# Autocorrelation stage: swapped copies written by ScalarE, residual added by a product with the identity

## The diff under test

ScalarE reads each bank of k, and of v, three times: it copies the whole, and then each half of the partitions into the other half of the second copy. The products with the exchanged matrices are gone. The residual xr becomes the first operand of y's accumulation, multiplied by an identity; ScalarE then copies y over xr, and VectorE's addition is gone. v's four copies are all written before wT's.

```diff
@@ -1785,8 +1785,9 @@
 TOPLAGS = 9
 
 
-KF, KS, VE, VES, VO, VOS, WE, WO, INV, INVS, INV_E, INV_ES, INV_O, INV_OS = range(14)
-MATRICES = 14
+KF, VE, VO, WE, WO, INV, INVS, INV_E, INV_ES, INV_O, INV_OS, SAME = range(12)
+MATRICES = 12
+C_HALF = P // 2
 
 
 def autocorrelation(nc, x_in, x_out, ctx_in, dft, eye):
@@ -1835,8 +1836,8 @@
         y_ready = [sem(f"y_ready{p}") for p in range(2)]
 
 
-        ahead = ["k0", "k1", "q"]
-        rest = ["v0", "v1", "v2", "wT", "v3", "w0", "w1"]
+        ahead = ["k", "q"]
+        rest = ["v0", "v1", "wT", "w0", "w1"]
         pairs = itertools.cycle([(0, 1), (2, 3), (4, 5), (6, 7)])
         before = [(name, next(pairs)) for name in ahead + ["corr"]]
         body = [((p, name), next(pairs)) for p in range(2) for name in ahead + rest + ["corr", "y"]]
@@ -1909,14 +1910,6 @@
                         nc.vector.tensor_tensor(prod[:, 0, t], PS[:, bank, :], kf[:, 0, t], ALU.mult)
                         nc.vector.tensor_tensor(prod[:, 1, t], PS[:, bank, :], kf[:, 1, t], ALU.mult).then_inc(free[bank], 1)
                     v.drain().then_inc(prod_ready, 1)
-
-                def add(b, it, p, last):
-                    v.wait_ge(x_tile[p].full, x_tile[p].turn(it))
-                    for i, (bank, turn) in enumerate(at("y", it, p, last)):
-                        v.wait_ge(full[bank], turn)
-                        part = xr[:, p, i * BANK:(i + 1) * BANK]
-                        nc.vector.tensor_tensor(part, part, PS[:, bank, :], ALU.add).then_inc(free[bank], 1)
-                    v.drain().then_inc(y_ready[p], 1)
 
                 def top_first(b, p):
 
@@ -1972,10 +1965,6 @@
 
                 def step(b, it, p, last):
                     top_first(b, p)
-                    if p == 1:
-                        add(b - 1, it, 0, last)
-                    elif not is_first(b):
-                        add(b - 1, it - 1, 1, False)
                     top_rest(b, p)
                     if not (last and p == 1):
                         product(b + 1, it, p, last)
@@ -1985,7 +1974,6 @@
                     weighted(b, it, p, last)
 
                 each_batch(v, step)
-                add(BATCHES - 1, PAIRS - 1, 1, True)
 
             @block.scalar
             def _(act):
@@ -1995,12 +1983,24 @@
                         last = nc.scalar.activation(out[:, j * BANK:(j + 1) * BANK], PS[:, bank, :], ACT.Copy)
                         last.then_inc(free[bank], 1)
 
+                def both_orders(where, plain, crossed):
+
+                    for j, (bank, turn) in enumerate(where):
+                        t = slice(j * BANK, (j + 1) * BANK)
+                        act.wait_ge(full[bank], turn)
+                        nc.scalar.activation(plain[:, t], PS[:, bank, :], ACT.Copy)
+                        nc.scalar.activation(crossed[C_HALF:P, t], PS[0:C_HALF, bank, :], ACT.Copy)
+                        nc.scalar.activation(crossed[0:C_HALF, t], PS[C_HALF:P, bank, :], ACT.Copy).then_inc(free[bank], 1)
+
                 def keys(b, it, p, last):
                     if not is_first(b):
                         act.wait_ge(prod_ready, b)
-                    for i in range(2):
-                        evacuate(at(f"k{i}", it, p, last), kf[:, i, :])
+                    both_orders(at("k", it, p, last), kf[:, 0, :], kf[:, 1, :])
                     act.drain().then_inc(kf_ready, 1)
+
+                def outputs(it, p, last):
+                    evacuate(at("y", it, p, last), xr[:, p, :])
+                    act.drain().then_inc(y_ready[p], 1)
 
                 def lags(b, slot, it, p, last):
 
@@ -2018,22 +2018,26 @@
 
                 def step(b, it, p, last):
                     more = not (last and p == 1)
+                    if p == 1:
+                        outputs(it, 0, last)
+                    elif not is_first(b):
+                        outputs(it - 1, 1, False)
                     if more:
                         keys(b + 1, it, p, last)
                     if not is_first(b):
                         act.wait_ge(wprod_ready, b)
-                    for i in range(3):
-                        evacuate(at(f"v{i}", it, p, last), vf[:, i, :])
+                    for i in range(2):
+                        both_orders(at(f"v{i}", it, p, last), vf[:, 2 * i, :], vf[:, 2 * i + 1, :])
+                    act.drain().then_inc(vf_ready, 1)
                     if not is_first(b):
                         act.wait_ge(wT_read, b)
                     evacuate(at("wT", it, p, last), wT[:, :])
                     act.drain().then_inc(wT_ready, 1)
-                    evacuate(at("v3", it, p, last), vf[:, 3, :])
-                    act.drain().then_inc(vf_ready, 1)
                     if more:
                         lags(b + 1, 1 - p, it, p, last)
 
                 each_batch(act, step)
+                outputs(PAIRS - 1, 1, True)
 
             @block.tensor
             def _(pe):
@@ -2051,8 +2055,7 @@
                 def keys(own, slot, it, p, last):
 
                     pe.wait_ge(kv_tile[slot].full, kv_tile[slot].turn(own))
-                    for i in range(2):
-                        transform(at(f"k{i}", it, p, last), [KF + i], [kv[:, slot, :]])
+                    transform(at("k", it, p, last), [KF], [kv[:, slot, :]])
                     pe.wait_ge(norm.ready[slot], own + 1)
                     transform(at("q", it, p, last), [KF], [norm.xn[:, slot, :]])
                     pe.drain().then_inc(norm.landed[slot].free, 16)
@@ -2076,25 +2079,26 @@
                     more = not (last and p == 1)
                     if more:
                         keys(it + p, 1 - p, it, p, last)
-                    for i in range(3):
+                    for i in range(2):
                         transform(at(f"v{i}", it, p, last), [VE + i], [kv[:, p, :]])
+                    pe.drain().then_inc(kv_tile[p].free, 16)
                     pe.wait_ge(w_ready, b + 1)
                     for j, (bank, turn) in enumerate(at("wT", it, p, last)):
                         pe.wait_ge(free[bank], turn)
                         for c in range(4 * j, 4 * j + 4):
                             done = nc.tensor.transpose(PS[:, bank, (c % 4) * P:(c % 4 + 1) * P], left[:, p, c, :], ident[:, :])
                         done.then_inc(full[bank], 1)
-                    transform(at("v3", it, p, last), [VE + 3], [kv[:, p, :]])
-                    pe.drain().then_inc(kv_tile[p].free, 16)
-                    pe.nop().then_inc(w_read, 1)
+                    pe.drain().then_inc(w_read, 1)
                     pe.wait_ge(wT_ready, b + 1)
                     for i in range(2):
                         transform(at(f"w{i}", it, p, last), [WE + i], [wT[:, :]])
                     pe.drain().then_inc(wT_read, 1)
                     if more:
                         lags(b + 1, it, p, last)
+                    pe.wait_ge(x_tile[p].full, x_tile[p].turn(it))
                     pe.wait_ge(wprod_ready, b + 1)
-                    transform(at("y", it, p, last), [INV_E, INV_ES, INV_O, INV_OS], [wprod[:, i, :] for i in range(4)])
+                    transform(at("y", it, p, last), [SAME, INV_E, INV_ES, INV_O, INV_OS],
+                              [xr[:, p, :]] + [wprod[:, i, :] for i in range(4)])
                     pe.drain().then_inc(wprod_read, 1)
 
                 each_batch(pe, step)
@@ -2327,10 +2331,10 @@
     def forward(size, freqs, ends, pad):
 
         re, im = spectrum(size, freqs, pad)
-        plain, swapped = np.concatenate([re, im], 1), np.concatenate([im, re], 1)
+        plain = np.concatenate([re, im], 1)
         if ends:
             plain[:, half] = spectrum(size, [size // 2], pad)[0][:, 0]
-        return plain, swapped
+        return plain
 
     def inverse(size, freqs, ends, sign):
 
@@ -2344,9 +2348,10 @@
         return same, crossed
 
     g = np.arange(half)
-    mats = [*forward(P, g, True, False), *forward(2 * P, 2 * g, True, True), *forward(2 * P, 2 * g + 1, False, True),
-            forward(2 * P, 2 * g, True, False)[0], forward(2 * P, 2 * g + 1, False, False)[0],
-            *inverse(P, g, True, -1.0), *inverse(2 * P, 2 * g, True, 1.0), *inverse(2 * P, 2 * g + 1, False, 1.0)]
+    mats = [forward(P, g, True, False), forward(2 * P, 2 * g, True, True), forward(2 * P, 2 * g + 1, False, True),
+            forward(2 * P, 2 * g, True, False), forward(2 * P, 2 * g + 1, False, False),
+            *inverse(P, g, True, -1.0), *inverse(2 * P, 2 * g, True, 1.0), *inverse(2 * P, 2 * g + 1, False, 1.0),
+            np.eye(P)]
     return np.stack(mats, 1).astype(np.float32)
 
 
```

## The computation

```python
def _autocorrelation(Q, K, V):          # Q = layernorm(x), K = V = ctx_4096
    q, k, v = heads of Q, K, V, as [B, H, L, d]           # L = 128
    qf = jnp.fft.fft(q, axis=2)
    kf = jnp.fft.fft(k, axis=2)
    corr = jnp.fft.ifft(qf * jnp.conj(kf), axis=2).real
    topk = int(C * np.log(L))                             # C = 2: 9 lags
    w, idx = jax.lax.top_k(corr.transpose(0, 1, 3, 2), topk)
    w = jax.nn.softmax(w, axis=-1)
    pos = jnp.arange(L)[:, None]
    out = jnp.zeros_like(v)
    for i in range(topk):
        g = jnp.minimum(idx[:, :, None, :, i] + pos, L - 1)
        out = out + w[:, :, None, :, i] * jnp.take_along_axis(v, g, axis=2)
    return out.transpose(0, 2, 1, 3).reshape(B, L, D)

x = x + _autocorrelation(_layernorm(x), ctx_4096, ctx_4096)
```

## Where the time went without the edit

| | |
|---|---|
| median of 3 runs | 5257.74 us (5241.1 to 5263.06) |
| the profiled execution | 5257.58 us, span 5255.8 us |
| PE busy in the span | 4771.7 us (91%) |
| DVE, ACT busy | 2434.1 us (46%), 1925.3 us (37%) |
| mean granted TensorE clock | 0.96 |
| first and last product of the stage start | 4401.5 us, 4888.1 us |

### One profiled run, no edit

How to read it: one execution, slowest core, us unless ns; L and a number is a source line. 1 busy time by engine, 2 the same in 40 slices (tenths; PEclk the granted TensorE clock), 3 DMA queues, 4 the chain that set the end, 5 groups by cost and what they waited for, 6 DMA issues and landing times. The chain is left out here.

```text
span 5255.8 us, 61343 instructions
## 1 busy us (share of the span) xinstructions
PE 4771.7 (91%) x21074; PEld 2751.1 (52%) x21074; DVE 2434.1 (46%) x5625; ACT 1925.3 (37%) x3619; POOL 106.3 (2%) x142
## 2 busy tenths in 40 slices
PE   8999999978887879998949999999999998999798
PEld 5555555645555544444635655656565553444344
DVE  3333333334444422221596648484764833777322
ACT  2222222236666610000475546363544612343000
POOL 0000000000000000000000000000000000000111
PEclk9999999889898989999979999999999999999999
DMA  2000000011111031112314444544444442111221
GB/s 106 24 24 24 24 24 24 16 52 50 41 49 42 33 111 48 40 48 112 148 69 171 146 169 146 187 149 162 161 152 165 143 164 93 69 68 64 105 74 66
DMA packets 104101, 467.82 MB, mean 89 GB/s; under 512 B 10834, under 2 KB 12755, under 8 KB 87507
## 3 DMA queue, kind: packets, MB, share of 16 engines
q1 hardware_dynamic: 103890, 465.00, 24.8%
HBM read 414.63 MB, written 50.33 MB: 88 GB/s over the span
## 5 line engine op out<-in xcount | busy, mean ns | idle before, releaser
L1750 PE MATMUL g_ps<-g_ring,g_xT 128*128 128x344 f32 x2048 | 600.8, 453 | 66.3 <-DVE g_s L1562 66.3
L1766 PE MATMUL g_ps<-g_ring,g_sT 128*128 128x512 f32 (+1 forms) x1408 | 610.0, 593 | 0.6
L1710 PE MATMUL g_ps<-g_ring,g_xT 128*128 128x344 f32 x2048 | 598.6, 455 | 8.5 <-DMA g_ring<-in_w_gate 7.8
L1750 PEld LDWEIGHTS g_ps<-g_ring,g_xT 128*128 128x128 f32 x2048 | 387.4, 190 | 264.6 <-issue 68.7
L1710 PEld LDWEIGHTS g_ps<-g_ring,g_xT 128*128 128x128 f32 x2048 | 390.8, 191 | 217.1 <-issue 15.9
L1628 ACT ACTIVATE g_spare_act<-g_high,g_small 128x1504 bf16<-128x1504 uint16 x256 | 394.2, 1540 | 205.6 <-DVE g_small L1528 122.9
L1766 PEld LDWEIGHTS g_ps<-g_ring,g_sT 128*128 128x128 f32 (+1 forms) x1408 | 265.6, 190 | 332.2 <-issue 330.6
L1628 ACT ACTIVATE g_spare_act<-g_low,g_small 128x1504 bf16<-128x1504 uint16 x256 | 394.3, 1541 | 118.9 <-DVE g_small L1528 105.5
L547 ACT ACTIVATE a_probs<-a_ps,a_nmax 128x128 f32<-128x128 f32 x512 | 180.9, 365 | 603.1 <-DVE a_nmax L459 601.9
L1501 DVE TENSOR_SCALAR_CACHE_REDUCE g_spare<-g_low,g_small 128x1248 uint16<-128x1248 uint16 x256 | 377.0, 1510 | 18.1 <-issue 5.6
L588 PE MATMUL a_ps<-a_wqkv,a_xT 128*128 128x512 f32 x768 | 369.1, 627 | 17.1 <-ACTq L522 12.2
(11 more groups left out here) (228 smaller groups left out, 6113.3 us busy)
## 6 DMA issues: line engine op xcount, KB each, us to landing
g_ring<-in_w_gate SPq DMA_DIRECT2D x64, 1376.0 KB, 6.3
g_ring<-in_w_up SPq DMA_DIRECT2D x64, 1376.0 KB, 5.9
g_ring<-in_w_down SPq DMA_DIRECT2D x80, 1024.0 KB, 5.0
a_xn<-in_x SPq DMA_DIRECT2D x16, 512.0 KB, 4.6
a_xt<-in_x SPq DMA_DIRECT2D x16, 512.0 KB, 4.6
x<-a_xt SPq DMA_DIRECT2D x16, 512.0 KB, 2.6
w_xn<-x SPq DMA_DIRECT2D x16, 512.0 KB, 4.1
w_cpad<-in_ctx SPq DMA_DIRECT2D x16, 512.0 KB, 3.6
```

What stands on the lines that cost most here:

```text
L1710: last = nc.tensor.matmul(PS[:, 4 + n % 4, 0:WIDE], xT[:, 2 * half + p, c, :], ring[:, b % RING, c * WIDE:(c + 1) * WIDE], start=(c == 0), ...
L1750: last = nc.tensor.matmul(PS[:, 4 + n % 4, 0:WIDE], xT[:, 2 * half + p, c, :], ring[:, b % RING, c * WIDE:(c + 1) * WIDE], start=(c == 0), ...
L1766: last = nc.tensor.matmul(PS[:, 2 * p + h, :], sT[0:q, p, c, :], ring[0:q, g % RING, col:col + BANK], start=(c == 0), stop=(c == len(IC) - 1))
```

## Forecast, written ahead of the run

TensorE was taken to set the pace; its net gain of 3.4 us per batch would be waited away behind wT, the period staying near 29.9 us, with only some 3 us saved at the ends: 5254 us, range 5230 to 5282.

## On the chip

Run time went up by 1.2%.

| | before | after |
|---|---|---|
| median | 5250.24 us (4 runs, 5241.1 to 5263.06) | 5313.78 us (4 runs, 5304.82 to 5320.84) |
| ratio | | 1.0122 (95% interval 1.0103 to 1.0141) |
| profiled execution, span | 5257.58 us, 5255.8 us | 5319.72 us, 5317.8 us |

The change makes the kernel 63.5 us slower. In the profiled executions all of it lies in this stage: from its first product to the start of the last row of y it took 4888.1 - 4401.5 = 486.6 us before and 4949.1 - 4399.0 = 550.1 us after, 63.5 us more.

What follows compares the result with a forecast made beforehand.

Steps and rivals of the forecast that it cites:

- What bounds the stage, and what is removed: TensorE sets the pace; six products per batch go, two come, net 3.4 us of 29.9; VectorE's additions bound nothing.
- Where the gain goes: On ScalarE wT stands behind all of v's writes; TensorE waits away its gain, some 3.5 us per batch.
- The price of a half-tile write: On ScalarE, a half-tile write costs 0.48 us back to back, like a whole one; v's twelve take 5.9 us.
- the dearer writes: ScalarE's chained half writes cost 0.60 us each, wT 1.4 us later per batch: about 5278 us; over 0.5% slower: 0.16.
- The clock: TensorE's product times are taken at full granted clock; a dip enters only on the slower side, near 5290 us.
- a dip behind the new waits: TensorE's granted clock dips after the new waits, on top of dearer writes: near 5290 us; over 0.5% slower: 0.16.
- both rivals: Half writes on ScalarE without overlap, about 5278 us, and TensorE's clock dip, near 5290; over 0.5% slower: 0.16.

## Afterwards

### Why the prediction was wrong

The forecast was about 5254 us, no change, with a range up to 5282. The measured 5313.78 us lies above it, 63.5 us more than the 5250.24 us before. The main cause of the outcome: in ScalarE's order the copy of wT, the transposed weights of the lags, stands behind the twelve writes of v, so TensorE, which has 3.4 us per batch less to do, waits 4.8 us in each for wT, and while it idles its granted clock falls, so that the w products (of the constant matrices with wT) behind the wait take 6.3 us instead of 3.7. With wT transposed and copied between v's two results in place of behind both, and the work of every engine the same, the kernel took 5229.36 us, 84 us less. The two extra products of the residual are a cost of their own on the engine that sets the pace: alone on the kernel before they gave 5267.38 us, against 5246.85 without them.

- **What bounds the stage, and what is removed.** The forecast: TensorE sets the pace, six products per batch go and two come, and VectorE's additions bound nothing. Right. TensorE's removed products came off in full (the k and v products fell from 179.0 to 92.5 us), and relieving VectorE brought nothing: with the residual's part alone a batch took 1.7 us more, the two added products.
- **Where the gain goes.** Right in mechanism: the forecast had ScalarE's chain of writes reach v's first bank 14.5 us after y's start (14.1 in the trace), wT stand behind the chain, and TensorE wait its gain of some 3.5 us away for wT.
- **The price of a half-tile write: the wrong size.** The forecast took 0.48 us from one write's start to the next, read from whole tiles, "as they have as many columns". Half-tile writes took 0.61. From v's first write to wT's copy that makes 7.48 us, against 6.17 with whole writes, so the wait was 4.8 us and not 3.5. With three whole writes per bank in their place, which leaves out the exchange of the halves, the wait was 3.5 us and the time 5283.53 us, 30 us less; some 21 of these are the shorter wait, the rest w rows that are 0.5 us shorter. The forecast had the dearer writes as its rival, at 5278 us (its own 1.4 us in each of 16 batches gives 5276).
- **The clock: the step that failed most.** The sum ran on 1.00 throughout, and a dip behind the new waits stood only in the rival, at some 12 us, for which it gave no working. It cost 2.6 us per batch, 42 us. With five useless products put into the wait the granted clock stayed at 1.00, the w rows took 3.70 us, and the kernel 5271.56 us, 42.2 us less. Even with the writes as cheap as forecast, the wait of 3.5 us brought the lower clock (w rows of 5.8 us on average), so 5254 us was out of reach in either case. Without these 2.1 us more the batch there would take about 30.0 us (an estimate: 32.06 measured, less 2.1), and the forecast had 29.9. A forecast that puts waits like these, of 3.5 or 4.8 us in a batch of some 30, into a stage that ran at full clock has to price the rows behind them at the lower level; behind the 1.5 us that were left with wT moved forward they kept their 3.7 us.
- **The sum of both rivals.** 5254 + 1.4 x 16 + 2.6 x 16 = 5318 us, against 5313.78 measured. That it comes so near is in part luck: the forecast counted from 5257.74 us, the median of three executions before, and with a fourth it is 5250.24. Both terms stood in the text; the first was priced about right, the second far too low, and both got too little weight (0.16 for slower by over 0.5%).
- **What stays open.** The two parts of the change cost more together than apart, in this stage 63.5 us against 27.3 and 25.0. Of the 11.2 us between them 7.9 are slower w rows (101.0 us in all, against 93.1 with the exchanged halves alone); why they are slower was not found. Another 3.7 us are the wait for wT in the last batch (4.44 us against 0.72).

The page "TensorE: Matmul & The Clock Gate" of the Trainium skill says, under "What's actually happening", that "the default state is throttled, and activity releases the throttle". This case agrees: rows at 1.00 before the wait, a mean of 0.56 over the w rows after 4.88 us of idleness, 1.00 again in the products behind them, and 1.00 throughout once the wait was filled with products.

The page "ScalarE: Activation LUTs" of the Trainium skill, under "What ACT_TABLE_LOAD costs", states about 93 ns of overlap between activations back to back, measured on tiles of 128 partitions. Whole tiles here overlapped by 0.60 - 0.48 = 0.12 us or more; half-tile writes crossing the partitions, of 0.59 us each and 0.61 apart, by nothing. The measurement decides.

### What to carry to other kernels

Work taken from the engine that sets the pace is worth only what the next wait lets through: follow each engine's program order and ask which copy stands in front of the one that the pacing engine needs next. Here an order of v, wT, v gained (5229.36 us against 5247.81 before) where v, v, wT lost. And a new wait on TensorE has two prices, the wait and the rows behind it at the lower clock; where the wait can't be removed, products that nothing needs can be cheaper than idling (42 us here). Moving an addition from an engine with room onto TensorE costs its full rows where TensorE is the limit (here 1.7 us in a batch of 29.7).

### What was not expected of the hardware

- ScalarE's activation on 64 partitions with 512 columns takes as long as one on 128 (0.59 and 0.60 us), but in a chain that writes the halves crosswise each starts 0.61 us after the last, where whole ones start 0.48 us apart, from the same bank too. In the chain of twelve whole ones the recorded duration of each grows from 0.60 to 0.71 us while the starts stay 0.48 apart, so a time per write is read from the starts.
- The cost of the lower clock varies from batch to batch: in the steady batches of the changed kernel the eight w rows took 5.20 to 6.64 us behind waits of 4.78 to 4.89 us; with whole writes 5.10 to 6.75 behind 3.46 to 3.56; with wT moved forward 3.69 or 3.70 behind 1.5.
